# Second attention: 128 instead of 64 columns in the stationary tile of values and ones

### What is the reference?

```python
k = x @ Wk                                            # Wk: 256 x 32
v = x @ Wv                                            # Wv: 256 x 32
q = jnp.einsum('btc,qcd->bqtd', x, Wq)                # 8 heads
wei = jnp.einsum('bqtd,bsd->bqts', q, k) * scale
wei = jnp.where(causal, wei, -jnp.inf)
wei = jax.nn.softmax(wei, axis=-1)
out = jnp.einsum('bqts,bsd->btqd', wei, v)
return out.reshape(b, t, -1) @ Wp + bp
```

### What does the change do?

The tile `v1` becomes 128 columns wide for each block of keys instead of 64, and the products with the probabilities use all of them and write all 128 rows of `O`. The 64 columns that are added hold ones, as the whole tile is set to 1.0 at the start and only the first 32 columns of each block are overwritten with values. `copy_out` still reads rows 0 to 63 alone.

```diff
@@ -1333,7 +1333,7 @@
-        v1 = sb("v1", [P, NT, 2 * HD])
+        v1 = sb("v1", [P, NT, P])
@@ -1588,7 +1588,7 @@
                 off = max(0, t - PER * half) * P
-                nc.tensor.matmul(O[half][:2 * HD, off:], v1[:, t, :], prob[c % 3][:, off:], start=(t == 0), stop=True,
+                nc.tensor.matmul(O[half][:, off:], v1[:, t, :], prob[c % 3][:, off:], start=(t == 0), stop=True,
                                  skip_group_check=(t > 0)).then_inc(pv_ps, 1)
```

### What did one profiled run look like?

One profiled execution on the slowest core, in us unless ns is written; L12 is line 12 of the kernel. 1 busy time (PEld: TensorE's weight loads), 2 busy tenths in 40 slices (PEclk: granted clock), 3 DMA queues, 4 the chain that ended last, 5 costly groups with the idle time before them and its releaser, 6 DMA issues. The chain is left out here.

```text
span 2356.4 us, 32665 instructions
## 1 busy us (share of the span) xinstructions
PE 2030.5 (86%) x10598; PEld 1513.3 (64%) x10599; DVE 1278.2 (54%) x2884; ACT 713.4 (30%) x1302; POOL 427.4 (18%) x404
## 2 busy tenths in 40 slices
PE   5888618998888938997997998994899999999997
PEld 4777618998888934444444444442678788788785
DVE  2556536576666564566565566454343554454453
ACT  2333202232222213552452443442531221222221
POOL 0033252012222023203202311110110110110110
PEclk9999759999999968998997999897999999999998
DMA  4122132222222123212211311212400000000000
GB/s 143 55 89 72 54 127 78 74 76 74 74 78 74 36 88 82 58 50 51 75 44 36 84 33 33 57 33 89 147 10 9 19 10 10 18 18 9 10 10 10
DMA packets 75537, 129.13 MB, mean 55 GB/s; under 512 B 9264, under 2 KB 58672, under 8 KB 73776
## 3 DMA queue, kind: packets, MB, share of 16 engines
q1 hardware_dynamic: 51040, 70.76, 9.7%
q0 software_dynamic: 14336, 47.50, 7.0%
q10 hardware_dynamic: 10064, 9.70, 1.2%
HBM read 80.49 MB, written 34.60 MB: 49 GB/s over the span
## 5 line engine op out<-in xcount | busy, mean ns | idle before, releaser
L1591 PE MATMUL mO<-mprob,mv 128*64 128x512 f32 (+3 forms) x768 | 336.2, 527 | 0.5 <-ACT mprob L1718 0.5
L1718 ACT ACTIVATE mprob<-mST 128x512 f32<-128x512 f32 (+3 forms) x384 | 184.9, 490 | 397.1 <-PE mST L1576 270.6
L1853 DVE TENSOR_REDUCE mnmax<-mS 128x1 f32<-128x128 f32 (+7 forms) x256 | 189.3, 755 | 167.0 <-PE mS L1554 166.5
L1248 ACT ACTIVATE eh<-epsH,ebias 128x256 f32<-128x256 f32 x288 | 136.8, 475 | 408.5 <-PE epsH L1212 354.1
L192 PE MATMUL fmm<-fha,fh 128*128 128x512 f32 x1024 | 245.3, 399 | 11.7 <-ACT fh L287 6.2
L192 PE MATMUL fmm<-fhb,fh 128*128 128x512 f32 x1024 | 242.0, 396 | 1.7 <-ACT fh L287 1.7
L192 PEld LDWEIGHTS fmm<-fha,fh 128*128 128x128 f32 x1024 | 192.7, 189 | 64.3 <-ACT fh L287 6.7
L1573 PEld LDWEIGHTS mST<-mq_rows,mk_rows 128*128 128x128 f32 x384 | 74.1, 193 | 231.0 <-ACT mprob L1718 153.4
L192 PEld LDWEIGHTS fmm<-fhb,fh 128*128 128x128 f32 x1024 | 191.5, 188 | 48.2 <-ACT fh L287 2.2
L327 ACT ACTIVATE fg<-fmm,fscl 128x512 f32<-128x512 f32 x128 | 88.0, 688 | 385.9 <-PE fmm L192 385.9
L277 POOL TENSOR_TENSOR fha<-fg,fha 128x512 fp32r<-128x512 f32 x64 | 82.5, 1290 | 605.4 <-ACT fha L297 605.4
(11 more groups left out here) (277 smaller groups left out, 4079.1 us busy)
## 6 DMA issues: line engine op xcount, KB each, us to landing
first_expert<-expert_weights_dram POOLq DMA_DIRECT2D x8, 2048.0 KB, 8.1
mchecked<-ffn_weights_dram SPq DMA_DIRECT2D x32, 352.0 KB, 3.1
fstaged<-ffn_weights_dram SPq DMA_DIRECT2D x20, 512.0 KB, 4.1
ex<-slots_dram SPq DMA_DIRECT2D x37, 256.0 KB, 2.7
results_dram<-ey ACTq DMA_DIRECT2D x37, 256.0 KB, 2.1
mq_rows<-mq_hi POOLq DMA_DIRECT2D x64, 128.0 KB, 2.5
axs<-xT_dram SPq DMA_DIRECT2D x4, 1024.0 KB, 7.1
axin<-x_dram SPq DMA_DIRECT2D x4, 1024.0 KB, 6.2
```

What stands on the lines that cost most here:

```text
L1248: nc.scalar.activation(h[:, m % 4], psH[m % 4][:], ACT.Relu, bias=bias[:, b, m:m + 1]).then_inc(h_act, 1)
L1591: nc.tensor.matmul(O[half][:2 * HD, off:], v1[:, t, :], prob[c % 3][:, off:], start=(t == 0), stop=True, skip_group_check=(t > 0)).then_in ...
L1718: nc.scalar.activation(prob[c % 3][:, off:], ST[c % 2][:, off:], ACT.Exp).then_inc(ex, 1)
L1853: nc.vector.tensor_reduce(nmax[:, i:i + 1], S[i % 2][:, :(i + 1) * P], X, ALU.max, negate=True).then_inc(mx, 1)
```

### How long did it take before?

| what | value |
|---|---|
| time, median | 2359.61 us |
| span of the profiled execution | 2356.4 us |
| TensorE busy, whole span | 2030.5 us, 86% |
| stretch of 890 to 1620 us (second attention): TensorE busy | 674.57 us of 730 |
| the same stretch: VectorE, ScalarE busy | 425.70 us, 300.98 us |
| the same stretch, by windows of 100 to 120 us: granted TensorE clock | 0.86 to 1.00 |
| products with the probabilities (L1591): two records each | 768 records, 336.2 us, 527 ns each |
| row maxima on VectorE (L1853) | 256, 189.3 us; 167.0 us idle before them, 166.5 us of it waiting for the scores |
| loads of scores (L1553) waiting for row maxima | 31.9 us in 38 waits |

### What was predicted before the run?

TensorE was taken to bound the second attention stage. Savings of 0.33 us without a mask, about 0.25 us as the mean, over 384 products gave 96 us; less a fifth, about 78 us, hence 2282 us, between 2240 and 2330.

### Did it help?

With 128 columns the kernel takes 2262.57 us (median of 4 runs, 2262.17 to 2269.2) against 2359.21 us (2358.27 to 2369.32) before: a ratio of 0.96 with a 95% interval of 0.9575 to 0.9624, or 96.6 us less. That is 0.25 us for each of the 384 products. The span of the profiled execution went from 2356.4 to 2260.9 us.

What follows compares the result with a forecast made beforehand.

Steps and rivals of the forecast that it cites:

- the limit of the second attention: In the second attention stage TensorE alone is busy nearly all the time, so its time lost between products counts.
- two loads that stood in the open: Chunk without a mask: hiding 0.19 us of the score's load and up to 0.14 us of the product's saves 0.33 us.
- Less behind a mask: In second-attention chunks with a mask, hiding the loads saves less than the 0.33 us of a chunk without one.
- 0.25 us as the mean over all products: Assumed mean saving for each of 384 products with the probabilities, with and without a mask, 96 us in all.
- A fifth taken off: Second attention: scores wait for VectorE's row maxima, whose DMA way has little to spare, so 96 us becomes about 78.
- The other side: Loads stay exposed as neighbours' data types differ; 384 products pay 0.055 us, 21 us: 2381 us; chance of slower 0.08.
- the four loads at the output projection: Around the 128-column output projection, loads read as those of four products begin in the same instant as the mask's load.

### Why was the prediction right, and where it was off?

**The main cause.** A head is worked through in 12 chunks of keys, each with a transposed score, a mask if it lies on the diagonal, and a product with the probabilities. These products, with a tile of 64 columns, stood between products of 128 columns (transposed scores, masks, scores of the next head): 11 changes of width and back per head, and at each the next weight load waited until the products before it were nearly through. With 128 columns there is no change, these waits are gone, and the kernel takes 96.6 us less. Four runs show it. With 96 columns, which is narrower than 128 too, the kernel took 2254.8 us, against 2262.57 with 128 and 2359.21 with 64. With the tile stored 128 wide but only 64 columns used it took 2359.81 us. With the products left at 64 columns but put in pairs, so that 112 changes and back fell away, it took 2322.65 us, 36.3 us less; with 128 columns the same order brought 7.0 us, nearly all of it where that kernel waits for ScalarE and the one with 64 columns does not (idle time ahead of these products 4.5 us against 0.5). So a change and back costs 0.26 us, if those 7.0 us are taken off, to 0.32 us.

**TensorE, busy nearly all the time, is the limit of the second attention: right.** The stage shrank by 95.1 us, the span by 95.5, and no other engine's work changed: in the stretch of the second attention VectorE is busy for 425.17 us after and 425.70 before.

**A saving of 0.33 us in a chunk without a mask, as two loads that stood in the open are hidden: right.** From the load of one transposed score to that of the next it is 1.43 us before and 1.09 after, 0.34 us. The split into 0.19 us of the score's load and 0.14 of the product's does not show: the product's load begins 0.43 us after the score's in both, and all of the saving lies between the product's load and the next score's. The Trainium skill, "TensorE: Matmul & The Clock Gate", section "Architectural detail", says that TensorE's queue can pull weight loads ahead of products in flight; the trace agrees, as the next score's load now begins 0.66 us after that of the product, and before began 1.00 us after it.

**Less behind a mask: right; 0.25 us as the mean over all products: it came out, in part by luck.** Medians from one transposed score's load to the next: a chunk with a mask and a score of 384 queries took 1.45 us before and takes 1.16 after (0.29 us less), one of 256 queries 1.18 and 1.00 (0.18 less). In the chunk of 384 the product's load begins 0.16 us earlier behind the mask's, and the next score's load 0.45 us earlier behind the product's, but the mask's load begins 0.32 us later behind its score's (0.28 us before, 0.60 after). The masked chunk of 512 queries gains nothing in heads 0 to 6: 1.51 us before, 1.55 after in the mean. The product there now waits for an exponential that stands behind two copies of the output tile `O` on ScalarE:

```profile
1112.35 0.58 ACT L1681 ACTIVATE matt<-mO 32x512 f32<-32x512 f32 x1
1112.94 0.59 ACT L1682 ACTIVATE msums<-mO 32x512 f32<-32x512 f32 x1
1113.56 1.12 ACT L1718 ACTIVATE mprob<-mST 128x512 f32<-128x512 f32 x2
```

```profile
1114.20 0.30 PEld L1591 LDWEIGHTS mO<-mprob,mv 128*128 128x128 f32 x2 [0.30 <-ACT mprob L1718]
```

Chunks beside the scores of the next head gain 0.18 to 0.61 us. Two products that follow each other, at the end of a head, have no change between them to save, and pay the longer load: from the first to the second of them it was 0.44 us before, and is 0.60 (medians, from the starts of their loads). All this comes to 96.6 / 384 = 0.25 us. The forecast had set its 0.25 without a price for any of these places, and some 6 of the 96.6 us came with the clock (75 us of the stage at the lower level before, 50 after).

**A fifth taken off because the row maxima of VectorE and their way through the DMA queue would make TensorE wait: the step that failed.** It took 18 us off a sum of 96 us (a fifth would be 19), and the measured gain is 96.6 us. The idle time of TensorE ahead of the scores of the next head, which wait for row maxima, grew from 27.1 to 31.4 us only. The idle time ahead of the transposed scores, the one that late maxima from the DMA queue would lengthen, is 3.0 us in both. What took more off is ScalarE, which the forecast did not name: the idle time ahead of the products with the probabilities grew from 0.5 to 4.5 us, and the masked chunk of 512 queries takes 1.55 us where it takes 1.22 in three of the four last heads, without that wait. That is an estimate of 28 times 0.33 us, or 9 us. The page after shows the idle times (line, count | busy us, mean ns | idle us before, releaser):

```profile
L1591 PE MATMUL mO<-mprob,mv 128*128 128x512 f32 (+3 forms) x768 | 333.3, 523 | 4.5 <-ACT mprob L1718 4.3
...
L1573 PE MATMUL mST<-mq_rows,mk_rows 128*128 128x512 f32 (+3 forms) x384 | 239.9, 635 | 3.0 <-DMA mq_rows<-mnmT_lo 3.0
...
L1553 PE MATMUL mS<-mk_rows,mq_rows 96*128 96x512 f32 (+3 forms) x384 | 126.6, 402 | 31.4 <-DVE mnmax L1853 26.4
```

These waits are already inside the measured mean of 0.25 us, so nothing was left to take off, and the forecast came out 19 us too high, at 2282 us, though within its range of 2240 to 2330. VectorE had more room than its waits suggested: before its row maxima it stood idle for 167.0 us, and after for 108.2.

```profile
L1853 DVE TENSOR_REDUCE mnmax<-mS 128x1 f32<-128x128 f32 (+7 forms) x256 | 188.0, 756 | 108.2 <-PE mS L1554 107.7
```

**The other side, in which the loads stay in the open because the data types of the neighbours differ, and each product pays a longer load, 21 us in all: fell.** The data types did not change, and the loads run ahead now. Its price counted one load for each of 384 products, but each product has two: the 768 loads are busy for 48.5 us more (124.0 against 75.5). (In the same way the four loads at the output projection that it read as four products belong to two.) Yet the longer load is not quite free, as the forecast had it: with 96 columns instead of 128 (170 ns a load instead of 197) the kernel took 7.8 us less. The chunk with a mask and 384 queries goes from 1.161 to 1.133 us there, by about as much as the load in the median (192 to 165 ns), and the chunk without a mask does not gain (1.085 and 1.091). That this difference lies in the load is read from the trace and was not isolated by a run of its own.

### What carries over to other kernels?

When products of different stationary width alternate on TensorE, look at where each weight load starts relative to the one before, not at the busy share. If loads run ahead between equal widths and wait at the change, pad the narrow tile with columns that nobody reads, no further than to the width that removes the change (96 here, better than 128), or put the narrow products next to each other. Before taking something off a gain for engines that "already make TensorE wait", look at what stands in their queue at the place where TensorE will come earlier; their idle time alone does not tell. VectorE, idle for 167.0 us before its row maxima, cost little here; ScalarE, busy for 31% of the span, cost about 9 us where two copies stood ahead of an exponential.

### What was not expected of the hardware?

- A product of 96 columns runs with its 128-column neighbours as one of 128 does, and is 7.8 us better over 384 products; 64 columns, the least that the work needs, take 96.6 us more than 128.
- The busy time of TensorE on the page hid the waiting. It fell from 2030.5 to 1931.5 us, by 99.0 us, though the columns that are streamed are the same, and the share stayed at 86 and 85%:

```profile
PE 1931.5 (85%) x10598; PEld 1543.1 (68%) x10599; DVE 1276.3 (56%) x2884; ACT 711.2 (31%) x1302; POOL 427.3 (19%) x404
```

- The masks' loads (bf16 behind a score in fp32r) did not run ahead with equal widths either: the mask's load began 0.61 us after the score's (1114.74 to 1115.35), after 0.41 us of idle time, while the product's load behind it began at once. The more queries the score has, the later it begins: 0.55, 0.60 and 0.66 us after the load of a score of 256, 384 and 512 (medians). Why is left open.
- A tile narrower still did not wait. Once a head the row maxima are transposed, with a stationary tile of 8 columns, and before the change its load began 0.13 us after that of a 128-column score, where the load of the 64-column product begins 0.43 us after one:

```profile
1126.65 0.19 PEld L1573 LDWEIGHTS mST<-mq_rows,mk_rows 128*128 128x128 f32 x1 [1.27 <-ACT mprob L1718]
1126.78 0.08 PEld L1560 LDWEIGHTS mS<-mident,mnmax 128*8 128x8 f32 x1
```

So not every narrow tile makes a change that waits. What sets this one apart, no run shows.
